# A routing stage reworked in chunks, and experts that scatter their own output rows

### What does this kernel compute?

```python
x = x + gnn(layernorm(x)) + mix(layernorm(x))      # gnn: 80000 edges, 8 heads
xf = layernorm(x)                                  # 2500 x 512
logits = xf @ gate_w.T                             # 8 experts, the best one is taken
comb = one_hot(argmax(logits))                     # softmax over one logit is 1
h = silu(einsum('nd,eid->nei', xf, w1)) * einsum('nd,eid->nei', xf, w3)   # w1, w3: 8 x 256 x 512
y = einsum('nei,edi->nd', h * comb[:, :, None], w2)                       # w2: 8 x 512 x 256
y = y + gelu(xf @ sw1.T) @ sw2.T                   # sw1: 256 x 512, sw2: 512 x 256
out = x + y
```

### What was edited?

The division, the sum, the statistics and the normalization go in five chunks of four tiles. Each tile is normalized and turned once. The gate's 8 columns and the shared expert's 256 columns are one matrix `gate_up`; its product has the nodes in the output's rows, is copied to SBUF, passes Gelu there, and is turned per tile before the shared down projection. The 26 weight matrices come in another order (the shared ones, the up projections, then the down projections) and are turned among the tiles. x plus the shared expert's output is stored to a table `tab_r`. The experts' loop gathers each list tile's rows from that table too, adds them on VectorE where ScalarE copied before, and scatters the sum into the output; the padding has row number N there, which the bounds check leaves out. The table of expert results and `write_result` are gone.

```diff
@@ route_and_share, sync @@
+            for m in range(RAWS, len(MATRICES)):
+                load(m)
+            per = NB // RESIDUAL_STORES
+            for i in range(RESIDUAL_STORES):
+                sp.wait_ge(s["y_added"], (i + 1) * per)
+                sp.dma_start(tab_r[i * per * L:(i + 1) * per * L, :].rearrange("(t p) f -> p t f", p=L), x_sb[:, i * per:(i + 1) * per, :]).then_inc(residual_out, 16)
@@ route_and_share, vector @@
-            link(v.tensor_tensor(by_head, by_head, inverse[:, :].unsqueeze(2).broadcast_to([L, NB * HEADS, D]), ALU.mult))
-            link(v.tensor_tensor(x_sb[:, :, :], x_sb[:, :, :], sums[:, :, :], ALU.add))
...
-            in_turns(v, NB // STAGED, ((0, stage),), STAGED)
...
+            share_out(0)
+            add_up(0)
+            for c in range(NC):
+                if c + 1 < NC:
+                    share_out(c + 1)
+                normalize(c)
+                if c + 1 < NC:
+                    add_up(c + 1)
...
-            in_turns(v, PAIRS, ((0, stage_again), (2, add_shared)), 2)
+            for t in range(NB):
+                dve.wait_ge(s["y_done"], t + 1)
+                v.tensor_tensor(x_sb[:, t, :], ps_y[t % 2][0:L, :], x_sb[:, t, :], ALU.add).then_inc(s["y_added"], 1)
@@ route_and_share, tensor @@
-                ins = t_.matmul(ps_logit[:, DS(n * EXPERTS, EXPERTS)], xn2_t[q % 2][:, k, :], ffn["gate"][:, k, :], start=k == 0, stop=k == KF - 1)
+            def hidden_and_gate(t):
+                pe.wait_ge(s["kept"], t + 1)
+                if t >= 2:
+                    pe.wait_ge(s["hg_kept"], t - 1)
+                for k in range(KF):
+                    ins = t_.matmul(ps_hg[t % 2][0:L, 0:HG], xn2_t[t % 2][:, k, :], ffn["gate_up"][:, k, :], start=k == 0, stop=k == KF - 1)
+                ins.then_inc(s["hg_done"], 1)
...
+            for m in range(BEFORE):
+                turn_matrix(m)
+            for t in range(NB + 1):
+                if t < NB:
+                    turn_tile(t)
+                if t >= 1:
+                    hidden_and_gate(t - 1)
+                if t < NB:
+                    for m in matrices_at(BEFORE, AT_COUNT, t, NB):
+                        turn_matrix(m)
+            for m in range(AT_COUNT, AT_COUNT + 3):
+                turn_matrix(m)
             pe.wait_ge(s["prefix_set"], 1)
...
-            in_turns(t_, PAIRS, ((1, hidden), (0, turn_again), (2, down)), 2)
+            for t in range(NB + 1):
+                if t < NB:
+                    turn_hidden(t)
+                if t >= 1:
+                    down(t - 1)
+                if t < NB:
+                    for m in matrices_at(AT_COUNT + 3, len(MATRICES), t, NB):
+                        turn_matrix(m)
@@ run_experts @@
-                nc.gpsimd.indirect_dma_start(rows[:, :], None, tab_x, bass.IndirectOffsetOnAxis(ap=index[:, 0:1], axis=0)).then_inc(s["gathered"], 16)
+            for t in range(TOKEN_TILES + 3):
+                if t < TOKEN_TILES:
+                    pool.wait_ge(s["turned"], t + 1)
+                    nc.gpsimd.indirect_dma_start(rows[:, :], None, tab_x, bass.IndirectOffsetOnAxis(ap=tokens["id"][:, t:t + 1], axis=0)).then_inc(s["gathered"], 16)
+                if t == 2:
+                    pool.wait_ge(residual_out, 16 * RESIDUAL_STORES)
+                if t >= 3:
+                    pool.wait_ge(s["y_set"], t - 1)
+                if 2 <= t <= TOKEN_TILES + 1:
+                    nc.gpsimd.indirect_dma_start(residual[:, :], None, tab_r, bass.IndirectOffsetOnAxis(ap=tokens["id"][:, t - 2:t - 1], axis=0)).then_inc(s["residual_in"], 16)
+                if t >= 3:
+                    nc.gpsimd.indirect_dma_start(out, bass.IndirectOffsetOnAxis(ap=tokens["place"][:, t - 3:t - 2], axis=0), y[:, :], None,
+                                                 bounds_check=N - 1, oob_is_err=False).then_inc(s["y_out"], 16)
...
+            def add_residual(t):
+                dve.wait_ge(s["y_done"], t + 2)
+                dve.wait_ge(s["residual_in"], t * 16 + 16)
+                if not isinstance(t, int) or t > 0:
+                    dve.wait_ge(s["y_out"], t * 16)
+                v.tensor_tensor(y[:, :], ps_y[:, :], residual[:, :], ALU.add).then_inc(s["y_set"], 1)
...
-                pe.wait_ge(s["y_kept"], t + 1)
+                pe.wait_ge(s["y_set"], t + 1)
...
-def write_result(nc, tokens, x_sb, tab_y, out):
```

More of the change, by code:

```diff
@@ L49 @@
 RECS = 4
+RESIDUAL_STORES = 5
 BIG = 1e38
@@ L1403, in _, with route_and_share, wide @@
             in_turns(nc.scalar, TURNS, ((0, lay_weights),), TURN)
-def route_and_share(nc, a, const, ffn, x_sb, sums, denominators, spare, raw_space, tokens, tab_x, lists):
+def route_and_share(nc, a, const, ffn, x_sb, sums, denominators, spare, raw_space, idle, tokens, tab_x, tab_r, residual_out, lists):
     ident, tri, ones, row, eps = (const[k] for k in ("ident", "tri", "ones", "row", "eps"))
     IH = INNER // P
[L1415 to L1423, removed]
+    CHUNK = 4
+    NC = NB // CHUNK
+    STAGED, RAWS = 4, 3
+    HG = EXPERTS + INNER
+    LOW = 14
+    BEFORE, AT_COUNT = 6, 11
+    MATRICES = [("L0_ffn_sw1", 0), ("L0_ffn_sw2", 0)]
+    MATRICES += [(name, e) for e in range(EXPERTS) for name in ("L0_ffn_w1", "L0_ffn_w3")] + [("L0_ffn_w2", e) for e in range(EXPERTS)]
+    assert NC * CHUNK == NB
+    def wide(m):
+        return MATRICES[m][0] in ("L0_ffn_sw2", "L0_ffn_w2")
     with ExitStack() as ctx:
@@ L1433, in sem @@
             return ctx.enter_context(nc.semaphore(name))
-        raw = [raw_space[:, i * KF * INNER:(i + 1) * KF * INNER] for i in range(3)]
-        gate_rows = sb("gate_rows", [EXPERTS, F])
+        raw = [raw_space[:, i * KF * INNER:(i + 1) * KF * INNER] for i in range(RAWS)]
+        rest = raw_space[:, RAWS * KF * INNER:RAWS * KF * INNER + STAGED * F]
+        staged = [rest[0:L, h * F:(h + 1) * F] for h in range(STAGED)]
+        gate_rows = rest[0:EXPERTS, 0:F]
+        listed = rest[0:TOKEN_TILES, F:F + RECS * P].bitcast(I32).rearrange("p (j x) -> p j x", j=RECS)
+        listed_f = rest[0:TOKEN_TILES, 2 * F:2 * F + P]
+        xn2_t = [one[:, 0:KF * L].rearrange("p (k n) -> p k n", k=KF) for one in idle]
+        hid_low = sb("hidden_low", [L, LOW, HG])
+        hid_high = spare[0:L, 0:(NB - LOW) * HG].rearrange("p (t c) -> p t c", c=HG)
+        shared_t = [sb(f"shared_t{h}", [P, IH, L]) for h in range(2)]
         inverse = sb("inverse", [L, NB * HEADS])
@@ L1476, in _, with matrices_at @@
+        def matrices_at(first, last, step, steps):
+            share = last - first
+            return range(first + share * step // steps, first + share * (step + 1) // steps)
         @block.sync
         def _(sp):
-            sp.dma_start(gate_rows[:, :], a["L0_ffn_gate_w"]).then_inc(s["gate_in"], 16)
-            sp.dma_start(raw[0].rearrange("p (i f) -> p i f", f=F), a["L0_ffn_sw1"].rearrange("(i p) f -> p i f", p=P)).then_inc(loaded[0], 16)
-            sp.dma_start(raw[2].rearrange("p (k i) -> p k i", k=KF), a["L0_ffn_sw2"].rearrange("(k p) i -> p k i", p=P)).then_inc(loaded[2], 16)
@@ L1482, in load @@
[L1482 to L1490, removed]
+            sp.dma_start(gate_rows, a["L0_ffn_gate_w"]).then_inc(s["gate_in"], 16)
@@ new lines, in load @@
+            def load(m):
+                name, e = MATRICES[m]
+                if m >= RAWS:
+                    sp.wait_ge(weights_turned, m - RAWS + 1)
+                whole = a[name][e, :, :] if name in ("L0_ffn_w1", "L0_ffn_w2", "L0_ffn_w3") else a[name]
+                rows = raw[m % RAWS].rearrange("p (k i) -> p k i", k=KF) if wide(m) else raw[m % RAWS].rearrange("p (i f) -> p i f", f=F)
+                sp.dma_start(rows, whole.rearrange("(k p) f -> p k f", p=P)).then_inc(loaded[m % RAWS], 16)
@@ L1492, in _ @@
+            for m in range(RAWS):
+                load(m)
             sp.wait_ge(s["filled"], 1)
@@ L1507, in _ @@
             pool.wait_ge(s["iotas"], 1)
[L1509 to L1514, removed]
+            for n in range(NB):
+                pool.wait_ge(s["staged_set"], n + 1)
+                nc.gpsimd.dma_start(tab_x[n * L:(n + 1) * L, :], staged[n % STAGED]).then_inc(xn2_out[n % STAGED], 16)
             for q in range(STAGED):
@@ L1524, in _ @@
                                              ids[:, t:t + 1], None).then_inc(written[j], 16)
-            for j in range(RECS):
+            for j, one in enumerate(lists):
                 pool.wait_ge(written[j], 16 * (NB // RECS))
-            pool.sem_inc(scattered, 1)
+                nc.gpsimd.dma_start(listed[:, j, :], one.rearrange("(c p) o -> c (p o)", p=P)).then_inc(s["listed_in"], 16)
         @block.vector
@@ L1544, in _ @@
[L1544 to L1558, removed]
-            in_turns(v, NB // STAGED, ((0, stage),), STAGED)
+            def tiles(c):
+                return range(c * CHUNK, (c + 1) * CHUNK)
+            def share_out(c):
+                at, heads = slice(c * CHUNK, (c + 1) * CHUNK), slice(c * CHUNK * HEADS, (c + 1) * CHUNK * HEADS)
```

(160 more changed lines are left out.)

175 lines of the change are left out of this document (38 added, 137 removed).

### Where does the old version spend its time?

How to read it: one execution, slowest core, us unless ns; L and a number is a source line. 1 busy time by engine, 2 the same in 40 slices (tenths; PEclk the granted TensorE clock), 3 DMA queues, 4 the chain that set the end, 5 groups by cost and what they waited for, 6 DMA issues and landing times. The chain is left out here.

```text
span 3087.2 us, 61474 instructions
## 1 busy us (share of the span) xinstructions
PE 2585.4 (84%) x16639; PEld 1699.8 (55%) x16640; DVE 2339.1 (76%) x4723; ACT 708.6 (23%) x1319; POOL 1500.3 (49%) x1562
## 2 busy tenths in 40 slices
PE   2399989599999999999992199999999998688990
PEld 2266654377777777777771154555555554675440
DVE  3567843499999999999998888888888888522111
ACT  0133331144444444444441100000000000331220
POOL 0233310366666666666660077777777776130113
PEclk6699989799999999999996599999999999689995
DMA  4012122777777777777774077777777776520224
GB/s 134 4 59 62 59 78 98 139 202 201 203 201 200 201 201 202 201 200 201 203 197 169 9 211 210 210 210 210 210 210 210 209 210 183 165 74 17 81 75 143
DMA packets 196487, 483.43 MB, mean 157 GB/s; under 512 B 51110, under 2 KB 81250, under 8 KB 195651
## 3 DMA queue, kind: packets, MB, share of 16 engines
q0 software_dynamic: 116400, 372.54, 44.5%
q1 hardware_dynamic: 55457, 84.04, 8.5%
q10 hardware_dynamic: 24562, 26.03, 2.6%
HBM read 435.38 MB, written 47.03 MB: 156 GB/s over the span
## 5 line engine op out<-in xcount | busy, mean ns | idle before, releaser
L1065 POOL DMA_INDIRECT rows_v<-target_rows,edge_dst x672 | 662.5, 986 | 413.5 <-PE ps_heads L1160 307.4
L1386 PE MATMUL ps_sum<-messages,node_onehot 128*125 128x512 f32 x1344 | 741.0, 640 | 77.6 <-DVE messages L1362 69.9
L1341 POOL DMA_INDIRECT rows_e<-message_rows,edge_dst x672 | 635.3, 945 | 346.4 <-issue 203.5
L1114 DVE SCALAR_TENSOR_TENSOR z<-w_abs,corner 128x256 f32<-128x256 f32 x1344 | 559.8, 478 | 1.3 <-ACT w_abs L1178 1.3
L1133 PE MATMUL ps_u<-edge_space,source_onehot_t 125*128 x4032 | 505.8, 275 | 32.9 <-DVE source_onehot_t L1094 28.6
L1178 ACT ACTIVATE w_abs<-ps_w 128x1024 f32<-128x1024 f32 x336 | 344.2, 1024 | 688.4 <-PE ps_w L1148 683.6
L1362 DVE TENSOR_TENSOR messages<-rows_e,ps_beside 128x1024 f32<-128x1024 f32 x336 | 410.2, 1221 | 103.4 <-DMA rows_e<-message_rows,edge_dst 97.8
L1100 DVE TENSOR_TENSOR rows_v<-rows_v,ps_u 128x520 f32<-128x520 f32 x672 | 456.1, 696 | 11.6 <-DMA rows_v<-target_rows,edge_dst 5.6
L1133 PEld LDWEIGHTS ps_u<-edge_space,source_onehot_t 125*128 125x128 bf16 x4032 | 393.6, 98 | 86.1 <-issue 34.4
L1387 PEld LDWEIGHTS ps_den<-edge_space,node_onehot 128*125 128x125 f32 x1344 | 253.1, 188 | 326.3 <-issue 326.3
L1148 PE MATMUL ps_w<-ident,rows_v 128*128 128x128 f32 x2688 | 367.3, 280 | 0.0
(11 more groups left out here) (390 smaller groups left out, 2606.5 us busy)
## 6 DMA issues: line engine op xcount, KB each, us to landing
scores<-score SPq DMA_DIRECT2D x1344, 8.0 KB
edge_ids<-local_ids ACTq DMA_DIRECT2D x112, 187.5 KB
edge_space<-in_L_ffn_w_dram SPq DMA_DIRECT2D x24, 512.0 KB, 4.4
rows_v<-target_rows,edge_dst POOLq DMA_INDIRECT x672
rows_e<-message_rows,edge_dst POOLq DMA_INDIRECT x672, 3.7
source_parts<-edge_space SPq DMA_DIRECT2D x20, 380.9 KB
edge_space<-source_parts SPq DMA_DIRECT2D x4, 1904.3 KB
token_rows_out<-token_y SPq DMA_DIRECT2D x27, 256.0 KB, 2.8
```

The costliest lines, as they stand in the source:

```text
L1065: nc.gpsimd.indirect_dma_start(rows[q][:, j, :], None, tab_v, bass.IndirectOffsetOnAxis(ap=edge["dst"][:, tile:tile + 1], axis=0)).then_in ...
L1114: ins = v.scalar_tensor_tensor(z[h][:, c, :], w_abs[h][:, c, :], corner[:, c:c + 1], w_abs[h][:, c, :], ALU.subtract, ALU.mult)
L1341: nc.gpsimd.indirect_dma_start(rows[q][:, j, :], None, tab_e, bass.IndirectOffsetOnAxis(ap=edge["dst"][:, tile:tile + 1], axis=0)).then_in ...
L1386: nc.tensor.matmul(ps_sum[h][:, :], onehot[h][:, j, :], messages[h][:, j, :], start=j == 0, stop=j == GROUP - 1)
```

### How fast was the old version?

| what | us |
|---|---|
| median of 3 runs | 3093.24 (3088.78 to 3095.16) |
| the profiled execution, its own time | 3089.13 |
| its span in the profile | 3087.2 |
| TensorE, VectorE, ScalarE, GpSimd busy | 2585.4, 2339.1, 708.6, 1500.3 |

### What was expected?

The prediction took TensorE to bound both routing passes and to be busy 6.7 of 7.1 us per expert tile. Savings of 50 - 10 + 60 = 100 us gave 2992 us, range 2960 to 3030 us.

### Did it help?

Run time went down by 2.9%.

The changed kernel takes 3004.80 us (median of 4 runs, 2997.64 to 3008.84) against 3093.34 us: a ratio of 0.9713, with a 95% interval of 0.9692 to 0.9735. That is 88.5 us less, inside the predicted range and 13 us above the predicted time.

A forecast was written before the change was run, and what follows sets the result against it.

The forecast's parts named there:

- The result stage, predicted at 60 us less: End of the kernel: the 66 us from the first result gather go, leaving one addition and one scatter, about 6 us.
- The experts' loop, predicted at 10 us more: Experts, some 191 us or 7.1 us a tile: two more indirect transfers per tile make it 7 to 8 us.
- a ring of residual gather, scatter and addition: Experts, per tile: one buffer each for residual and result chains gather issued, scatter issued, landed, addition; 7 to 8 us.
- The rival: Experts: each tile waits in turn for 10.92 us landings, 173 us more, about 3156 us; chance of slower 0.03.
- Routing, predicted at 50 us less: From 2620 us to about 2829 us before the change; predicted to end near 2776 us.
- a first tile at 2642 us: Start of routing: in chunks the first normalized tile needs a fifth of the time, then waits for six weight matrices.
- The three phases: Routing after its first tile: 60 us to the logits, 8 for counting, 60 for shared down projection with remaining matrices.
- The estimate of 39 us for the merged product: Routing's first pass: 160 passes of 264 columns at 0.47 us spacing, against 34.0 and 42.6 us for two products.
- The step that failed: End of routing: node lists hidden behind the shared down projection, with no time of their own; routing ends near 2776 us.
- the first phase: Start of routing: chunks bring the first normalized tile at about 2642 us instead of 2668.5 us.
- the 100 us: Whole kernel: total predicted saving, 50 - 10 + 60 us.

### Why was the prediction right, and which terms were wrong?

The main cause of the outcome: routing became shorter by 58 us and the end of the kernel by 57 us, and a new transfer gave 28 us of it back. The old result stage and what hangs on the last product fell from 71.7 us to 15.0 us. Routing, up to the experts' first gather, fell from 209.8 us to 151.7 us in a kernel whose five residual stores move 5 rows each; with the full stores it is 174.6 us, and the gather then lands 4.5 us later still. That kernel with small stores took 2978.7 us, the changed kernel 3004.8 us. Counted from the start of routing, 466.1 us became 350.9 us without the full stores (115 us less) and 379.2 us with them: 115 less 28 is the measured 87 us of the two profiles (88.5 us between the medians).

- **The result stage, predicted at 60 us less.** Right. The 20 gathers of the expert rows, with landings of up to 10.92 us in the chain of waits, are gone, and one addition and one scatter are left. From the start of the last product to the end it is 56.7 us less in the two profiles (71.7 and 15.0 us). With the old experts and the old result stage behind the new routing the kernel took 3034.9 us, and 72.7 us passed from the last product to the end.
- **The experts' loop, predicted at 10 us more because of a ring of residual gather, scatter and addition at 7 to 8 us.** Too large. The ring fits: a tile takes 6.6 us, and TensorE's products are the chain up to the last three tiles. With the stores small, first gather to last product takes 184.5 us, as before (184.6 us). Of the 5.1 us more in the changed kernel, 4.5 us are the first gather's late landing. The rival, in which a tile's ring waits for landings of 10.92 us, does not occur: residual rows land after 3.4 us and the scattered ones after 2.9 us (medians).
- **Routing, predicted at 50 us less.** It was 58 us less with the small stores and 35 us with the full ones. The prediction's own terms do not give its 50: a first tile at 2642 us and phases of 60, 8 and 60 us end at 2770 us where it wrote 2776, and 2829 less 2776 is 53. The three phases came near their sizes (60, 8 and 60 us predicted; 67.7 us from first tile to logits, 7.8 us of counting, 52 to 54 us for the shared down projection). The estimate of 39 us for the merged product, which measured 45.5 us, and 40.9 us with one chunk, was sound.
- **The step that failed: the lists of nodes were to be ready behind the shared down projection, so that the experts could begin at its end.** TensorE finished routing 149 us after it began (predicted: some 155), at 2777 us of the profile, but its next real work began at 2810 us. The sum had no term for the five stores of 1000 KB, which are issued on SyncE behind the last weight load, from 2762 to 2801 us. They held the block open after the indices were ready at 2791 us, and with the weight loads they delayed the lists. With small stores the indices were ready 150.5 us after routing began instead of 163.3 us, and the first gather followed 1.2 us later. Issued instead at the start of the experts' block, they gave the same 3004.9 us, because the first residual gather then waited 26.3 us for them. The cost is their 40 us or so of transfer, begun too late to hide, and not the place where the wait is booked.
- **The reason given for the first phase, an early first tile, was wrong.** The first tile did come 28 us earlier, but with one chunk instead of five, and a first tile 17.5 us later, the kernel took 3003.9 us. With the chunks TensorE waits 2.2 us four times, the product behind three of these waits takes 3.3 to 3.6 us instead of 1.95 us, and the lead is nearly gone. What is left of it when the logits are complete, 2.9 us, is lost in the wait behind the stores.

The prediction also misread why the first tile came late before the change. It named the division, the sum and the statistics over all tiles. But VectorE then waited another 10.67 us for the deviation from ScalarE, which was copying turned weight matrices. In the kernel with one chunk, where the matrices come in the new order, that wait is 0.38 us, and the first tile comes 37.1 us after routing begins instead of 47.4 us. Of these timeline rows the first, third and fourth are of the kernel before, the second is of the kernel with one chunk, and the last of the kernel with small stores:

```profile
2668.23 0.28 DVE L1548 RECIPROCAL rstd<-deviation 125x20 f32<-125x20 f32 x1 [10.67 <-ACT deviation L1727]
2659.29 0.28 DVE L1567 RECIPROCAL rstd<-deviation 125x20 f32<-125x20 f32 x1 [0.38 <-ACT deviation L1739]
2728.97 0.17 DVE L1580 TENSOR_SCALAR tiles_i<-ps_count 125x8 int32<-125x8 f32 x1 [6.99 <-PE ps_count L1668]
2827.01 0.69 DVE L1605 TENSOR_TENSOR x_sb<-ps_weight,x_sb 125x512 f32<-125x512 f32 x1 [1.02 <-PE ps_weight L1689]
2775.57 0.69 DVE L1623 TENSOR_TENSOR x_sb<-ps_hidden_gate,x_sb 125x512 f32<-125x512 f32 x1 [1.90 <-PE ps_hidden_gate L1679]
```

What shortened routing most is the second pass. From the slots (each node's place in the lists) to the last addition of the shared expert it fell from 94.9 us to 52.2 us with small stores, 43 us of the 58, since its up projection and second turning left it. The logits came 10 us earlier, and counting took 7.8 instead of 14.1 us, because VectorE waits 1.02 us for TensorE in it where it waited 6.99. The first pass, in one chunk, grew only from 49.4 to 53.1 us by taking the up projection and five matrices in. That split is read from traces; no run undid the merged product or the order of the matrices alone.

Two more runs bound the side causes. With the last 12 weight matrices loaded in 8 partitions only, the kernel took 2989.0 us, and with the stores cut as well 2976.6 us, against 2978.7 us with the stores alone cut. So the loads cost 16 us beside the full stores and, within the spread of the runs, nothing without them.

So the predicted time came within 13 us partly by luck, as the errors in the 100 us partly cancelled: 8 us too little for routing without the stores, 10 us too much for the ring, 3 us too much for the end, and 28 us left out.

### What carries over to other kernels?

When a change replaces a read at the end by a table written earlier, give the writing its own term: its bytes at the rate that such a store shows, from the moment the last of its data or its queue is free, against the first reader. If that does not fit into work that is already there, moving the issue only moves the wait. An engine that does nothing but issue transfers still counts when a block ends. And a head start at the front of a pass is worth only what the rest of the pass does not give back, so price the pauses that pipelining in chunks introduces.

### What did the runs show of the hardware?

One store of 1000 KB kept SyncE at its issue for 8.3 us (median of the five in the changed kernel); the same kind of store took 0.26 us to issue in the result stage before, where the five came some 10 us apart. The busy times, granted clock, DMA share and rate of a stretch in which little but these stores moves, and of its last part, of the kernel after (start:end and length, then engines' busy us in order PE, PEld, DVE, ACT, POOL, then clock, share, GB/s):

```profile
2777.00:2802.00 25.00, 0.30 (x1) 0.18 (x1) 1.42 (x7) 0.00 (x0) 2.57 (x5) 0.56 0.34 120
2786.00:2802.00 16.00, 0.30 (x1) 0.18 (x1) 1.33 (x6) 0.00 (x0) 0.00 (x0) 0.50 0.33 127
```

In its last 16 us hardly anything else moves, and they run at 127 GB/s with a third of the DMA engines' time in use, while in another stretch of this kernel, shown below, 238 GB/s pass at a share of 0.76. Five stores of 1000 KB at 127 GB/s take some 40 us, an estimate from these rows that fits the 39.0 us of their issue. The Trainium skill ("DMA: Bandwidth & Descriptors", "Why a DMA increments its semaphore by 16 and not by 1") says that a transfer runs on the largest number of engines, up to 16, that divides the slowest dimension of both its sides; for 125 partitions that gives 5 of 16, an estimated share of 0.31. The measured 0.33 is near it, but no run here stored the same bytes from another number of partitions, so that this sets the 40 us is not shown.

The scatters of 4-byte node numbers landed after 5.5 us (median) before and after 9.2 us beside the weight loads and the stores. With the stores cut it was 7.8 us, with the late loads cut 5.9 us, with both cut 5.6 us.

TensorE's granted clock differed between the two first passes. Before the change, TensorE was busy for 48.77 of the 49.00 us from 2669 to 2718 us, with turning tiles and the gate's products, at a granted clock of 0.50, the 1.2 GHz level. After it, the 68 us from 2647 to 2715 us have a mean of 0.87, between that level and the full 2.4 GHz. Two windows of the kernel after (columns as above, behind start:end and length), the first right behind a chunk's wait of 2.2 us, the second following it:

```profile
2673.50:2677.10 3.60, 3.56 (x12) 2.74 (x13) 3.56 (x4) 0.58 (x1) 2.30 (x4) 0.63 0.76 238
2677.10:2684.00 6.90, 6.90 (x37) 5.96 (x36) 5.03 (x9) 2.87 (x6) 0.00 (x0) 0.95 0.24 81
```

The clock averages 0.63 behind the wait and 0.95 thereafter, which is where the product of 3.32 us stands beside those of 1.95 us. Three of the four waits of 2.2 us between chunks are followed by such a slow product; the first is not, and the product behind it takes 1.95 us. The Trainium skill ("TensorE: Matmul & The Clock Gate", "HAM oscillation — how this bites in real kernels") describes restarts at the lower rate behind longer waits, for DMA, in another kernel. Three of the four waits here fit that and one does not, so that the wait alone brings the lower clock on is not shown. That the higher clock is part of why the merged product cost the first pass so little is likely from these rows, but no run separates it.
